# Where the gate's transposes and the routed products stand among the up blocks of a vision-transformer layer

## The diff under test

The gate's turn moves from behind the fifth up block to behind the sixth, so the sixth up block takes its place in the bank rotation (use 7) and the turn takes use 8. ScalarE does the fifth gelu ahead of the gated high part, and the later gelus move up by one place each against the folded high part and the gelu high parts. The routed products move from between the seventh and eighth up block to behind the eighth. The last round has the same change. No instruction is added or left out.

```diff
-IN, UP, TURN_GATED, OUT, DOWN = (0, 1), (2, 3, 4, 5, 6, 8, 9, 10), 7, 11, (12, 13)
+IN, UP, TURN_GATED, OUT, DOWN = (0, 1), (2, 3, 4, 5, 6, 7, 9, 10), 8, 11, (12, 13)
...
# ScalarE, rounds 1 to 31
                 gelu_tile(mid, 3)
+                gelu_tile(mid, 4)
                 if in_range(tail):
                     gated_hi(tail, bank(i, TURN_GATED))
-                gelu_tile(mid, 4)
+                gelu_tile(mid, 5)
                 if in_range(back):
                     fold_hi(back)
-                gelu_tile(mid, 5)
+                gelu_tile(mid, 6)
                 gelu_hi(mid, 0)
-                gelu_tile(mid, 6)
+                gelu_tile(mid, 7)
                 gelu_hi(mid, 1)
                 gelu_hi(mid, 2)
-                gelu_tile(mid, 7)
                 gelu_hi(mid, 3)
...
# ScalarE, last round
             gelu_tile(last, 3)
+            gelu_tile(last, 4)
             gated_hi(last - 2, bank(GROUPS, TURN_GATED))
-            gelu_tile(last, 4)
...
# TensorE, rounds 1 to 31
                 mlp_up(mid, 4)
                 pe.wait_ge(act_gelu, HC * mid + 3)
+                mlp_up(mid, 5)
                 if in_range(tail):
+                    pe.wait_ge(act_gelu, HC * mid + 4)
                     turn_gated(tail, bank(i, TURN_GATED))
-                pe.wait_ge(act_gelu, HC * mid + 4)
-                mlp_up(mid, 5)
                 pe.wait_ge(act_gelu, HC * mid + 5)
                 mlp_up(mid, 6)
+                pe.wait_ge(act_gelu, HC * mid + 6)
+                mlp_up(mid, 7)
                 if in_range(tail):
                     routed(tail, rows_ps)
-                mlp_up(mid, 7)
                 if in_range(back):
                     dft(back)
...
# TensorE, last round: the same moves
```

More of the change, by code:

```diff
@@ L1871, in _ @@
             pe.wait_ge(act_gelu, HC * last + 3)
+            mlp_up(last, 5)
+            pe.wait_ge(act_gelu, HC * last + 4)
             turn_gated(last - 2, bank(GROUPS, TURN_GATED))
-            pe.wait_ge(act_gelu, HC * last + 4)
-            mlp_up(last, 5)
             pe.wait_ge(act_gelu, HC * last + 5)
             mlp_up(last, 6)
+            pe.wait_ge(act_gelu, HC * last + 6)
+            mlp_up(last, 7)
             routed(last - 2, rows_ps)
-            mlp_up(last, 7)
             pe.wait_ge(act_gelu, HC * last + 7)
```

## The computation

```
h   = patches(x) @ tok_W                                  # 768 -> 256
x1  = layernorm(h)
mod = gelu(x1 @ mod_w1 + b1) @ mod_w2 + b2                # 256 -> 1024 -> 256
y   = irfft(rfft((x1 @ in_w + in_b) * mod) * rfft(kernel))
h   = h + y @ out_w + out_b
x2  = layernorm(h)
w   = softmax(x2 @ router_W + router_b), top 2 of 6 kept, renormalised
h   = h + x2 @ base_W.T + base_b + (x2 @ shared_A.T) @ shared_B.T
        + sum_e w[e] * (x2 @ routed_A[e].T) @ routed_B[e].T
```

## Where the time went without the edit

| | us |
|---|---|
| time, median of 3 (lowest, highest) | 1224.62 (1223.53, 1224.68) |
| the profiled execution's own time | 1225.13 |
| its span | 1223.2 |
| busy: TensorE, VectorE, ScalarE, GpSimd | 1206.7, 934.6, 696.2, 329.5 |
| granted TensorE clock, mean | 0.998 of full speed |
| one up block (first matmul of the fourth to that of the fifth, one round) | 574.33 to 575.40 |
| the routed products (first matmul to that of the eighth up block) | 579.45 to 580.52 |
| the gate's gated rows on VectorE (start, length) | 576.12, 0.46 |

### Its profile

How to read it: one execution, slowest core, us unless ns; L and a number is a source line. 1 busy time by engine, 2 the same in 40 slices (tenths; PEclk the granted TensorE clock), 3 DMA queues, 4 the chain that set the end, 5 groups by cost and what they waited for, 6 DMA issues and landing times.

```text
span 1223.2 us, 20338 instructions
## 1 busy us (share of the span) xinstructions
PE 1206.7 (99%) x7734; PEld 1145.4 (94%) x7734; DVE 934.6 (76%) x2411; ACT 696.2 (57%) x1287; POOL 329.5 (27%) x369
## 2 busy tenths in 40 slices
PE   9899999999999999999999999999999999999998
PEld 8899999999999999999999999999999999999986
DVE  5677777888777788777787777787777787778877
ACT  6555656555656556656556665556665556564442
POOL 3332222232322232222332231322232322232320
PEclk9999999999999999999999999999999999999999
DMA  7222233312332312332212332212332222322101
GB/s 249 71 49 64 78 83 72 75 37 64 83 83 70 72 38 69 83 83 70 63 46 70 82 83 69 49 60 70 82 83 69 44 61 74 83 78 39 27 14 35
DMA packets 132128, 84.76 MB, mean 69 GB/s; under 512 B 111815, under 2 KB 125998, under 8 KB 128190
## 3 DMA queue, kind: packets, MB, share of 16 engines
q1 hardware_dynamic: 132030, 83.46, 26.3%
HBM read 43.07 MB, written 12.85 MB: 46 GB/s over the span
## 4 chain that ended last, share of the span: by engine, by line
PE 78%; DVE 10%; ACT 7%; DMA 3%; issue 2%; POOL 0%; SPq 0%; ACTq 0%; DVEq 0%
PE rotating L1467 13%; PE rotating L1469 12%; PE rotating L1468 12%; PE rows_ps L1467 10%; PE rows_ps L1469 9%; PE rows_ps L1468 9%; PE turn L1745 4%; ACT L670 3%; ACT gelu L670 3%; DMA prod<-spec_y 2%; PE turn L1517 2%; PE turn L1467 1%; PE turn L1469 1%; PE rotating L1589 1%; PE turn L1468 1%
## 5 line engine op out<-in xcount | busy, mean ns | idle before, releaser
L530 POOL TENSOR_TENSOR gelu_l<-gelu,gelu_h 128x784 fp32r<-128x784 f32 x62 | 116.0, 1892 | 362.3 <-ACT gelu_h L675 356.4
L1467 PE MATMUL rotating<-x_h,w_h 128*128 128x392 f32 x512 | 180.7, 353 | 0.2
L1467 PE MATMUL rotating<-gelu_h,w_h 128*128 128x392 f32 x512 | 178.0, 348 | 0.0
L1468 PE MATMUL rotating<-x_l,w_h 128*128 128x392 f32 x512 | 174.5, 341 | 0.0
L1469 PE MATMUL rotating<-x_h,w_l 128*128 128x392 f32 x512 | 174.4, 341 | 0.0
L1468 PE MATMUL rotating<-gelu_l,w_h 128*128 128x392 f32 x512 | 174.4, 341 | 0.0
L1469 PE MATMUL rotating<-gelu_h,w_l 128*128 128x392 f32 x512 | 174.2, 340 | 0.0
L1467 PE MATMUL rows_ps<-tokw_h,patches_h 128*128 128x256 f32 x570 | 163.4, 287 | 0.6 <-DVE patches_l L893 0.5
L1468 PE MATMUL rows_ps<-tokw_l,patches_h 128*128 128x256 f32 x570 | 160.4, 281 | 0.0
L1469 PE MATMUL rows_ps<-tokw_h,patches_l 128*128 128x256 f32 x570 | 160.0, 281 | 0.0
L525 POOL TENSOR_TENSOR patches_l<-patches,patches_h 128x384 fp32r<-128x384 f32 (+1 forms) x96 | 93.7, 1006 | 227.0 <-ACT patches_h L622 227.0
(11 more groups left out here) (295 smaller groups left out, 3060.2 us busy)
## 6 DMA issues: line engine op xcount, KB each, us to landing
patches<-dram_x_rest SPq DMA_DIRECT2D x30, 1152.0 KB, 5.5
out<-h_sb SPq DMA_DIRECT2D x30, 384.0 KB, 2.5
prod<-spec_y SPq DMA_TRANSPOSE x90, 3.1
patches<-dram_x_first SPq DMA_DIRECT2D x2, 384.0 KB, 5.3
h_sb<-dram_x_second SPq DMA_DIRECT2D x1, 768.0 KB, 7.0
patches<-dram_x_fourth SPq DMA_DIRECT2D x1, 768.0 KB, 9.7
h_sb<-dram_first SPq DMA_DIRECT2D x2, 320.0 KB, 3.1
gelu<-dram_w SPq DMA_DIRECT2D x1, 512.0 KB, 8.0
```

The costliest lines, as they stand in the source:

```text
L530: pool.tensor_tensor(gelu_l[:, 2 * j:2 * j + 2, :], gelu[:, 2 * j:2 * j + 2, :], gelu_h[:, 2 * j:2 * j + 2, :].bitcast(F32), ALU.subtract)\
L1467: pe.matmul(ps, w_h, x_h, start=first, stop=False, skip_group_check=onto_read)
L1468: pe.matmul(ps, w_h, x_l, start=False, stop=False, skip_group_check=onto_read)
```

## Measured

Change in run time: -0.34%.

The changed kernel takes 1220.94 us, median of 18 runs (1219.64 to 1223.78); the kernel before, beside it, 1224.78 us (1223.53 to 1227.08, 18 runs). The ratio is 0.9966, with a 95% interval of 0.9958 to 0.9973: 3.8 us less in the medians, and between 3.3 and 5.1 us by the interval. On another chip, in 5 runs, the same changed kernel came to 0.9960 (0.9947 to 0.9973).

A forecast was written before the change was run, and what follows sets the result against it. TensorE, busy 99% of the span, was taken to set the time, so reordering only returns gaps: 0.25 or 0.15 us a round over thirty rounds, 4.5 to 7.5 us, giving 1219.0 us, between 1215.0 and 1223.5.

The forecast's parts named there:

- The turn waits for VectorE's gated rows: Gate's turn, kernel before: its weight load waits 0.39 us, really for VectorE's gated rows, which end at 576.58.
- The sixth block fills that wait: Gate's turn: sixth up block runs during the wait; the 1.56 us loop then holds the eighth block, leaving 0.15 us.
- 0.25 us won a round: Fifth block's end to DFT: 5.12 us becomes 4.87, or 0.15 us won with a little waiting at the DFT.
- The routed products behind the eighth block do no harm: Routed products end at 581.34; VectorE's adds behind them fit before the DFT's end and delay nothing.
- The DFT gets its folded low part just in time: Before the DFT: folded high part comes 0.82 us later, low part ends at 581.26 instead of 580.44.
- The feared case: Folded low part slips half a microsecond further, DFT waits 0.4 us each round, 1229 us; slower had chance 0.12.
- The sum: Whole run: 0.25 or 0.15 us a round over thirty rounds with a gate's turn, 4.5 to 7.5 us gained.

## Review

### Why the prediction was right, and where it was off

The prediction was 1219.0 us, in a range of 1215.0 to 1223.5, and faster. Measured were 1220.94 us, so direction and range hold, while the 3.8 us won are less than the 4.5 to 7.5 that its sum gave. The main cause of the gain is the later turn, which no longer waits for VectorE's gated rows. With the turn moved alone, the kernel took 1223.86 us against 1226.31 (0.9984, 0.9972 to 0.9996) and won 3.76 us between the DFTs of rounds 3 and 31; with the routed products moved alone it took 0.9993 of the time of before, which is no clear difference, and lost 0.7 us there. Together they win 6.34 us between these rounds: behind the later turn, the move of the routed products is worth the other 2.6. Against that, the medians are only 3.8 us apart, so some 2.5 us are given back in the first rounds and behind round 31 (1.2 to 3.0 by the interval).

- *The turn waits for VectorE's gated rows, though the profile names a gelu.* It holds. The rows of the kernel before:

```profile
575.62 1.07 ACT L670 ACTIVATE gelu<-rotating,consts 128x392 f32<-128x392 f32 x2
...
576.12 0.46 DVE L1091 TENSOR_TENSOR norm<-rows_ps,gate_wide 128x288 f32<-128x288 f32 x1
...
576.69 0.28 PEld L1589 LDWEIGHTS rotating<-ident,norm 128*96 128x96 f32 x3 [0.39 <-ACT gelu L670]
```

The turn's wait asks for the third gelu, the first of the two in that row, which ended at 576.21; the gated rows ended at 576.58, 0.11 us ahead of the turn's weight load. With a block more ahead of the turn, the whole 11.1 us of that wait went away.
- *The sixth block fills that wait and the eighth takes over the wait of the seventh, since the loop turn, gated high part, gelu stays in front of it.* It holds. The loop was taken as 1.56 us and measured 1.54, and the wait of the up blocks for a gelu is 10.1 us over the run against 9.7 before. With the sixth gelu put ahead of the gated high part the wait fell to 1.3 us and the time to 1214.93 us against 1226.31 of the kernel before (0.9906), with 7.4 us less between rounds 3 and 31 than in the changed kernel: the order given in the change left more in each round than it gained.
- *0.25 us won a round, or 0.15 with a little waiting at the DFT.* Measured 0.23, from 36.94 to 36.71 us. The way from the end of the fifth block to the DFT was taken as 4.87 us and measured 4.84 (577.10 to 581.94), against 5.12 before, and 0.05 of the gain goes again between the DFT's first two matmuls.
- *The routed products behind the eighth block do no harm.* More than that, they have to stand there for the full gain: put back between the seventh and the eighth block, they waited 0.42 us a round for the low part of the gated rows. The prediction has no such term, and needs none for the order it forecast.
- *The DFT gets its folded low part just in time.* It holds in the rounds with a gate: low part at 581.86, DFT at 581.94. The feared case, 0.4 us of wait in each round and 1229 us, didn't come.
- *The sum: thirty rounds with a gate's turn, 4.5 to 7.5 us, with nothing outside them.* This is the step that failed in size: 3.8 us, between 3.3 and 5.1, were won. The forecast held because its range was wide, not because it had this term. ScalarE's new order also stands in the rounds that have no gate, where there is no turn and no wait to fill. In round 2 the folded high part comes a gelu later, and the first DFT waits 1.1 us for the low part. In round 1 the gelu high parts and GpSimd's splits behind them end later, the splits by 0.42 us counted from the round 0 transposes; VectorE's layer norm ends later with them, and the transposes of x1 start 0.41 us later (they wait 4.1 us, not 3.4). In the last round the eighth block waits 1.0 us, because the second gelu high part stands ahead of the sixth gelu there. With ScalarE's old list in rounds 1 and 2 both waits at the start went back, and the kernel took 1219.35 us against 1221.43 beside it, with overlapping intervals.

How much the ends give back is known in part. The last round gives back 0.6 us, and not the 1.0 of its wait: from the DFT of round 31 to the inverse DFT behind it the changed kernel takes 42.37 us and the kernel before 41.76, as the inverse DFT waits for VectorE's spectrum in both. With the sixth gelu put first in the last round the eighth block's wait fell to 0.3 us, but the inverse DFT waited 1.6 us in place of 0.4, and the kernel was no faster (0.9971 of the kernel before). The start gives back some 0.9 to 1.6 us through the order. The first number is an estimate: the DFT of round 3 starts 3.28 us later in the changed kernel's profile than in that of before, of which 1.29 are there at the round 0 transposes already and 1.1 go by the clock. The second is what two executions with nearly the same clock there (0.59 and 0.60) differ by at that DFT, with and without ScalarE's old list in rounds 1 and 2. What is left of the 2.5 us stays open.

### What to carry to other kernels

A wait is filled by moving work that is ready into it, and then the next wait in the same loop sets the pace; look for an idle stretch on the engine that closes the loop (here ScalarE, 0.81 us ahead of the gated high part) and put the blocking work, here the sixth gelu, there: that was worth 7.4 us more between rounds 3 and 31, on top of the change's 6.3. When one list serves all rounds, cost a new order also for the first rounds and the last, where the wait that it is made for doesn't exist. Where the profile names one releaser and its work had ended well before, read the other semaphores of that wait.

### What the runs showed of the hardware

**The time of one kernel spreads by more than the change, and goes with the granted clock.** In round 1 TensorE sits idle for over 3 us, and in most executions the granted clock falls there, for a different length in each. Stretches of the kernel before, the changed kernel, and the kernel with the turn moved alone: from and to, length, then the busy time (and number) of TensorE, its weight loads, VectorE, ScalarE and GpSimd, the granted TensorE clock, the busy share of the DMA engines and their GB/s.

```profile
45.00:50.00 5.00, 2.68 (x12) 2.71 (x13) 3.03 (x11) 1.92 (x4) 1.28 (x3) 0.75 0.00 0
50.00:55.00 5.00, 5.00 (x28) 5.00 (x26) 3.65 (x6) 1.53 (x3) 1.06 (x2) 0.90 0.28 52
```

```profile
45.00:50.00 5.00, 1.20 (x7) 1.01 (x6) 4.55 (x16) 1.02 (x2) 1.20 (x2) 0.78 0.00 0
50.00:55.00 5.00, 5.00 (x20) 5.00 (x19) 1.89 (x4) 1.84 (x3) 0.76 (x3) 0.54 0.18 35
```

```profile
45.00:50.00 5.00, 1.48 (x12) 1.51 (x13) 4.05 (x16) 1.40 (x3) 1.20 (x4) 1.00 0.00 0
50.00:55.00 5.00, 5.00 (x30) 5.00 (x29) 4.07 (x7) 2.05 (x4) 1.74 (x4) 1.00 0.28 52
```

1.00 is 2.4 GHz, and 0.54 says that between 50 and 55 us the changed kernel stood most of the time at the lower level, 1.2 GHz. The kernel with the turn alone, whose work up to here is the same, kept 2.4 GHz through an idle stretch as long. Its DFT of round 3 came 81.67 us after the round 0 transposes, against 84.19 in the changed kernel: 2.5 us less. Over 25 runs of the kernel before, those with a mean granted clock of 1.000 took 1224.2 to 1224.8 us and those with 0.995 took 1229.1 and 1229.3. The clock isn't all of it, as those with 0.999 took 1223.9 to 1227.2. The Trainium skill, "TensorE: Matmul & The Clock Gate", in "What's actually happening", says that the number of slow matmuls varies from run to run of one kernel. The runs here agree as far as they show it: over these 25 runs of one kernel the mean granted clock varied from 0.995 to 1.000, and the time by 5.5 us.

**Some small VectorE operations stretch while GpSimd works.** VectorE's timeline in round 1, with the last of GpSimd's splits (three instructions in one row), of the kernel before and then of the changed one:

```profile
39.78 0.16 DVE L983 TENSOR_TENSOR ln_tmp<-bn 128x4 f32<-128x4 f32 x1
39.97 3.06 DVE L984 TENSOR_SCALAR ln_tmp<-mean_var 128x4 f32<-128x4 f32 x1
41.02 2.96 POOL L525 TENSOR_TENSOR patches_l<-patches,patches_h 128x384 fp32r<-128x384 f32 x3
42.95 1.06 DVE L986 SCALAR_TENSOR_TENSOR ln_tmp<-ln_tmp 128x4 f32<-128x4 f32 x1
```

```profile
40.79 0.87 DVE L983 TENSOR_TENSOR ln_tmp<-bn 128x4 f32<-128x4 f32 x1
41.69 3.06 DVE L984 TENSOR_SCALAR ln_tmp<-mean_var 128x4 f32<-128x4 f32 x1
42.76 2.93 POOL L525 TENSOR_TENSOR patches_l<-patches,patches_h 128x384 fp32r<-128x384 f32 x3
44.67 1.04 DVE L986 SCALAR_TENSOR_TENSOR ln_tmp<-ln_tmp 128x4 f32<-128x4 f32 x1
```

Four elements a partition take 0.16 us elsewhere and here up to 3.06, while GpSimd splits weights and patches without a pause, to 43.98 us before and to 45.69 after. In all eight executions profiled here, the last stretched operation ends 0.01 to 0.03 us after the last of GpSimd's splits (before: 44.01 and 43.98), and the ones behind it take 0.16 to 0.17 us again. So the end of this layer norm, and with it the start of the transposes behind it, goes with the end of GpSimd's splits. The Trainium skill, "SBUF — State Buffer", in "Who interferes with whom", describes one pair of ports that VectorE and GpSimd take by an exclusive lock, the loser waiting for the whole instruction. The rows agree with one engine holding up the other, but the hold of 3.06 us is longer than any one of GpSimd's instructions there (1.38 us at most in these two), and no run here took GpSimd's work away.
